# Order of TensorE's work within an expert tile: transposes first, then gate and up in one run, then down

**Profiler page.** One profiled execution on the slowest core, in us unless ns is written; L12 is line 12 of the kernel. 1 busy time (PEld: TensorE's weight loads), 2 busy tenths in 40 slices (PEclk: granted clock), 3 DMA queues, 4 the chain that ended last, 5 costly groups with the idle time before them and its releaser, 6 DMA issues.

```text
span 700.3 us, 15419 instructions
## 1 busy us (share of the span) xinstructions
PE 548.9 (78%) x3392; PEld 459.5 (66%) x3393; DVE 424.3 (61%) x1431; ACT 254.7 (36%) x677; POOL 393.9 (56%) x334
## 2 busy tenths in 40 slices
PE   3777676575310069999999999999999999999950
PEld 3666455464210058888888888888888888888840
DVE  0559789577769026666666666666666666666633
ACT  1477465436430023333333333333333333333310
POOL 7722777777778715555555555555555555555540
PEclk9899889676655569999999999999999999999985
DMA  4695456255213213333333333333333333333338
GB/s 103 193 287 215 160 165 188 87 160 164 75 56 94 68 35 50 47 48 47 48 47 48 48 48 47 49 48 48 48 48 48 48 48 47 49 48 48 48 60 322
DMA packets 68673, 61.95 MB, mean 88 GB/s; under 512 B 9136, under 2 KB 58928, under 8 KB 68656
## 3 DMA queue, kind: packets, MB, share of 16 engines
q0 software_dynamic: 26880, 25.25, 22.7%
q1 hardware_dynamic: 40624, 34.42, 17.6%
q10 hardware_dynamic: 1152, 2.10, 0.8%
HBM read 33.99 MB, written 27.74 MB: 88 GB/s over the span
## 4 chain that ended last, share of the span: by engine, by line
PE 63%; POOL 18%; issue 7%; DVE 4%; DMA 4%; ACT 2%; SPq 1%; POOLq 0%; DVEq 0%; ACTq 0%
PE bank L1199 19%; POOL sent L406 15%; PE bank L1162 11%; PE bank L1164 10%; PE bank L1163 10%; PE bank L1181 9%; PE bank L1156 2%; POOL taps L397 2%; DMA w_raw<-sums 1%; DMA sent<-rows,send_to 1%; SPq L375 1%; PE bank L1056 1%; DMA sums<-taps,add_to 0%; DMA taps<-embedding,ids_sb 0%; PE bank L1029 0%
## 5 line engine op out<-in xcount | busy, mean ns | idle before, releaser
L480 POOL DMA_INDIRECT sums<-taps,add_to x144 | 223.4, 1551 | 207.5 <-DVE taps L982 187.1
L628 ACT ACTIVATE taps<-bank 128x512 f32<-128x512 f32 x144 | 86.1, 598 | 270.0 <-PE bank L1164 269.9
L406 POOL DMA_INDIRECT sent<-rows,send_to x128 | 133.6, 1044 | 63.6 <-issue 38.3
L1199 PEld LDWEIGHTS bank<-w_sb,taps 128*128 128x128 f32 x1152 | 139.5, 191 | 29.3 <-issue 29.2
L1199 PE MATMUL bank<-w_sb,taps 128*128 x1152 | 156.5, 279 | 0.3 <-ACT taps L634 0.3
L974 DVE COPY taps<-bank 128x256 f32<-128x256 f32 x144 | 61.1, 425 | 128.2 <-PE bank L1181 128.2
L1162 PE MATMUL bank<-w_high,xsT 128*128 x288 | 138.8, 482 | 0.0
L1164 PE MATMUL bank<-w_high,xsT 128*128 x288 | 114.9, 399 | 0.0
L1163 PE MATMUL bank<-w_low,xsT 128*128 x288 | 113.7, 395 | 0.0
L967 DVE SCALAR_TENSOR_TENSOR taps<-taps,rows,bank 128x512 f32<-128x512 f32 x144 | 107.7, 748 | 3.6 <-PE bank L1164 2.8
L1181 PE MATMUL bank<-ident,taps 128*128 128x128 f32 x576 | 86.8, 273 | 0.0
(11 more groups left out here) (166 smaller groups left out, 611.3 us busy)
## 6 DMA issues: line engine op xcount, KB each, us to landing
rows<-sent SPq DMA_DIRECT2D x144, 72.5 KB, 1.9
w_raw<-w SPq DMA_DIRECT2D x16, 512.0 KB, 5.5
w_sb<-w SPq DMA_DIRECT2D x8, 512.0 KB, 7.9
w_raw<-sums SPq DMA_DIRECT2D x16, 256.0 KB, 6.3
sums<-taps,add_to POOLq DMA_INDIRECT x144
sums<-zeros SPq DMA_DIRECT2D x1, 2112.0 KB, 17.0
sums<-h SPq DMA_DIRECT2D x8, 256.0 KB, 3.0
sent<-rows,send_to POOLq DMA_INDIRECT x128
```

The lines of the kernel that those rows point to most:

```text
L406: nc.gpsimd.indirect_dma_start(out=sent[:, :], out_offset=bass.IndirectOffsetOnAxis(ap=send_to_of[:, par, s, t:t + 1], axis=0), in_=rows_o ...
L480: nc.gpsimd.indirect_dma_start(out=sums[n % 2][:, :], out_offset=bass.IndirectOffsetOnAxis(ap=add_to[:, n:n + 1], axis=0), in_=y[:, n, :], ...
L628: nc.scalar.activation(gated[:, ring % 2, :], bank[ring % 2][:, :], ACT.Silu).then_inc(gated_ready, 1)
L1199: last = mm(bank[7][:, 0:D], hidT[:, k * P:(k + 1) * P], w2_sb[:, bass.ds(at[n] + k * D, D)], start=(k == 0), stop=(k == HK - 1))
```

**Starting point.**

| what | value |
|---|---|
| time, median of 3 (lowest to highest) | 700.22 us (700.06 to 701.66) |
| span of the profiled execution | 700.3 us |
| TensorE busy | 548.9 us, 78% |
| VectorE busy | 424.3 us, 61% |
| GpSimd busy | 393.9 us, 56% |
| ScalarE busy | 254.7 us, 36% |
| from 400 to 500 us: TensorE, VectorE, ScalarE, GpSimd busy | 100.00, 62.19, 35.82, 53.28 us |
| granted TensorE clock from 400 to 500 us | 1.00 |

**Task.**

```python
for e in range(E):                       # 16 experts, D 128, H 512, 4096 tokens
    h = jax.nn.silu(xf @ W1[e]) * (xf @ W3[e])
    out = out + tw[:, e:e + 1] * (h @ W2[e])
```

**Change tried.** On TensorE, gate of tile j + 1 moves from the head of the step to just ahead of up, behind the transposes of the product of tile j and of the rows of tile j + 2. On ScalarE, silu of tile j + 1 moves from the head of the step to its end. Nothing is computed otherwise.

```diff
             def step(j, n, rest):
-                if rest > 1:
-                    silu(j + 1, n + 1)
                 act.wait_ge(low_transposed, j + 1)
                 nc.scalar.copy(hidT[:, 0:HID // 2], bank[4][:, 0:HID // 2]).then_inc(hidT_low, 1)
                 if rest > 2:
                     copy_xsT(j + 2, n + 2)
+                if rest > 1:
+                    silu(j + 1, n + 1)
...
             def step(j, n, at, rest):
 
-                if rest > 1:
-                    gate(j + 1, n + 1, at[n + 1])
                 pe.wait_ge(hid_ready, j + 1)
                 for half, transposed in ((0, low_transposed), (1, high_transposed)):
                     for k in range(HK // 2):
...
                 if rest > 2:
                     transpose_xs(j + 2, n + 2)
                 if rest > 1:
+                    gate(j + 1, n + 1, at[n + 1])
                     up(n + 1, at[n + 1])
```

**Forecast.** TensorE was taken to bound the expert stage; the new loop adds 0.37 us of wait less 0.09 saved, 0.28 us on 143 tiles, 40 us (26 if VectorE starts 0.1 us sooner). Forecast 738 us, range 720 to 753.

**After the run.** Slower: a run takes 4.2% more time than it did.

The changed kernel takes 730.29 us (median of 4 runs, 728.0 to 731.22) against 700.14 us (4 runs, 699.93 to 701.66): 1.042 times the time before, 95% interval 1.04 to 1.0441. The profiled execution has a span of 727.4 us against 700.3 before, 27.1 us more.

A forecast was written before the change was run, and what follows sets the result against it.

The forecast's parts named there:

- The cause: Expert stage: without gate between up and the transposes, VectorE's 0.75 us product is uncovered; TensorE waits in each tile.
- The wait of 0.37 us a tile: TensorE before the transposes: 1.45 us chain through the product against 1.08 us left, so it stands still 0.37 us.
- the 0.15 estimated from the first tile: Product's end to the first transpose: 0.17 us as read, perhaps 0.15 at full clock.
- The 0.15 us from up's end to VectorE's start: Chain term between up's end on TensorE and the start of VectorE's product: 0.15 us; 0.1 us sooner was thought possible.
- The saving of 0.09 us a tile: TensorE, gate directly before up: a wide run following a wide run loses the extra 0.09 us once a tile.
- The prediction's other way: Product stays hidden behind down, TensorE remains the bound, 0.09 us saved on 143 tiles: 687 us; faster had chance 0.07.
- The base of the sum: Expert stage: tiles follow each other every 2.86 us or so; the net 0.28 us counts on 143 tiles.
- ScalarE's order, "costs nothing": ScalarE, silu moved to the step's end: its order costs nothing, as silu ends before up does.
- silu ends before up: ScalarE against TensorE: silu is finished before up ends, the reason given for ScalarE's order costing nothing.

**Why the prediction was right.**

Forecast: 738 us, slower with a chance of 0.9. Measured: 730.29.

**The cause, right.** The changed kernel is slower because in every tile TensorE's transposes now wait for VectorE's product, which gate had covered before. The prediction said that moving gate away from between up and the transposes uncovers VectorE's product, and that the loop transposes, gate, up, product, transposes then sets the pace. That is the main cause of the 30.2 us, and it was shown twice. With the transposes reading the product of the tile before, so that nobody waits for it, the changed kernel took 686.87 us, 43.4 less or 0.30 us a tile. With the product alone cut to half its columns (0.75 to 0.48 us) it took 695.41 us, 34.9 less, while the same cut in the kernel before took off 1.0 us. The Trainium skill, Perfetto Trace Analysis, Optimization Strategies, advises to optimise the engines that hold up the matmul engine; the two cuts show which kernel that is good for: the same VectorE instruction holds TensorE up in the new order and not in the old.

**The wait of 0.37 us a tile, too large.** It was the difference of 1.45 us (start of up's third matmul to the first transpose, through the product) and 1.08 us (from the same start to the end of down's turn on TensorE, read in the old order). The trace after has 1.36 us: 0.39 to the end of up, 0.16 to VectorE, 0.75 of product, and 0.06 to the transposes instead of the 0.15 estimated from the first tile, as the transposes now start together with their first weight load. 0.06 us of that come back behind it, for transposes to gate take 0.52 us instead of 0.46. That makes 1.36 - 1.08 + 0.06 = 0.34 us. The 0.15 us from up's end to VectorE's start, the shakiest term, held. The Trainium skill, Perfetto Trace Analysis, Summary: the profiler window per engine type, says that TensorE's ends are estimated and that the passing on of a semaphore lies outside the window; the trace agrees in so far as that gap stands between two records, and starts alone add up to the period: gate to up 0.78 us, to down 0.69, to the transposes 1.13, to the next gate 0.52, together 3.12.

**The saving of 0.09 us a tile, nearly right where it was used.** A wide product behind another is indeed shorter: up to down takes 0.69 us instead of 0.77. So the changed tile should be 0.34 - 0.08 = 0.26 us longer than most of the old ones, and it is, by 0.25. As a gain by itself it is smaller, for down to transposes takes 0.89 us even when nothing is waited for, 0.04 more than down to gate took; that leaves 0.05 us. The prediction's other way, the product hidden after all at 687 us, was therefore met by the 686.87 us of the run without the wait by luck: it had 0.09 us on 143 tiles, where the run gained 0.04 to 0.05 us a tile, and the rest is the cost of the loop's turns, told next.

**The base of the sum, wrong.** The prediction set the new tile against one of 2.86 us and multiplied by 143. Of the old tiles 107 did take 2.86 us in the mean, but 36 took 3.08: TensorE's program goes once round a loop for every four tiles, and lost about 0.2 us at each turn. The new order hides the turn in its wait. So the sum is (3.11 - 2.86) x 143 = 35.8 us, less 36 x 0.22 = 7.9 us, which leaves 27.9, where the traces differ by 27.1. This was the largest miss in the 40 us of the sum; the sum also ends at 740 us, 2 above the 738 that were stated. That it is the turn was measured: with 7 turns of that loop instead of 35 the kernel before took 694.55 us instead of 700.60, and the changed kernel with the same edit 728.57, no clear difference.

**ScalarE's order, "costs nothing".** Right for the changed kernel, where ScalarE stands idle until gate is there and starts silu 0.04 us behind it. But "silu ends before up" is a tie: silu ends at 481.41 us and up at 481.46, and VectorE starts 0.21 us behind silu's end, 0.15 to 0.16 behind up's. Silu, behind a gate that now comes late, is thus a second arm of the loop, as long as the one through up within about 0.02 us; a shorter up alone would hardly have helped. No run shortened silu. Done alone in the kernel before, ScalarE's part made it 3.2 us faster (697.48 us), since the copy for which down waits no longer stands behind silu. The change holds a small gain next to its large loss.

**Why the turn costs nothing without the wait.** The traces show when TensorE's sequencer reaches the loop's branch, and that the next tile's work starts 0.58 to 0.61 us after it at the soonest. In the kernel before it gets there 0.44 us after down's first matmul, since down has to wait about 0.2 us for the copies of its operands: 0.44 + 0.58 = 1.02 us, against the 0.85 that down covers. With ScalarE's part alone, where that wait is gone at the turn, it is 0.20 us after, and the next work comes 0.81 us after down, with no loss. In the new order without the wait for the product the branch starts 0.19 us ahead of down, and all tiles take 2.80 to 2.84 us.

**The two differences, 30.2 and 27.1 us.** The medians of the times differ by 30.2 us and the two traces by 27.1. In 20 other executions the kernel before has spans of 697.0 to 700.5 us, 698.9 in the median, so its trace of 700.3 is 1.4 us long. In those, the time is 1.7 to 2.0 us above the span; in the profiled execution of the changed kernel it is 2.9 (730.31 and 727.4), in the other three 1.7 to 1.9. That is some 2.5 of the 3.1 us; what lies outside the span in that one execution no row shows.

**What to carry to other kernels.**

An engine that is busy all the time in a pipelined loop is kept so by what stands between a result and its use. Before such a block is moved, take the chain from the start of the last matmul before it, through the other engine and back (here 1.36 us), and compare it with what is left in between (1.08 us): the excess comes once per tile. Look at every arm of that chain, for here silu's was as long as up's. The time gained by fewer switches between wide and narrow work (0.05 us here) is small against one uncovered instruction (0.30 us of wait). And count the tiles that are not typical, as a new wait also swallows what used to make them long.

**What the runs showed of the hardware that was not expected.**

- A turn of TensorE's loop cost about 0.21 us where down waits for its operands just before it (6.0 us for 28 turns), and nothing to be seen where it doesn't. Its compare-and-branch took 0.215 us in the median, and 0.58 us pass from its start to the next work.
- VectorE's product started 0.15 us after the modelled end of the matmul that it waited for, and 0.21 us after the end of silu where silu came last; ScalarE's silu started 0.04 us after the modelled end of its matmul.
- Transposes that are released by a wait start with their first weight load and take 0.52 us up to the next matmul; with the loads 0.11 us ahead it is 0.46 us.
- After a run of eight 128-column matmuls with nothing to wait for, the next transpose came 0.89 us and the next wide matmul 0.81 us after the run's start (the latter with ScalarE's part of the change alone); 0.85 us where the run's own loads had waited for their operands.
